# A selective-scan layer between two quantised feed-forward layers: its small stages in another order, D x on TensorE, the first statistics on ScalarE

## What was changed

D x is no longer a DVE step of the gate: POOL makes eight diagonal matrices of D once, and PE adds D x as the first matmul of each sum. The mean and variance of the first norm are no longer taken by two DVE instructions but by two ACT passes with accumulation. The relu part of softplus is written into u's buffer in place of a tile of its own, and softplus has one step a slot. The projection's fills are two and five slots apart in turn, their copies and the convolution taps follow two and three slots after. SiLU of x and of z share four slots a block, where each had three slots of its own. The transposes of the second norm go to bank xb. Adding the bias, rounding and dequantising on POOL, and the stages behind the scan, have new slots.

```diff
-AHEAD = -15
+AHEAD = -17
 X_LOAD, X_STATS, X_RSTD, X_QUANT, X_TRANS, X_EVAC, X_FFN, X_RES, X_SQUARE, X_RSTD2, X_NORM2, X_STORE, X_TRANS2, X_EVAC2 = (
-    AHEAD + i for i in (0, 2, 3, 4, 8, 9, 10, 13, 14, 14, 15, 16, 16, 17))
+    AHEAD + i for i in (0, 2, 3, 4, 8, 9, 10, 12, 13, 14, 15, 16, 16, 18))
+X_ROUND, X_DEQUANT = (AHEAD + i for i in (7, 7))
+X_BIAS = [AHEAD + PRE_STEP * j + i for j, i in enumerate((10, 6, 6, 6))]
-IN_SLOT = [24, 28, 31, 35, 38, 42, 45, 49, 29, 33, 36, 40, 43, 47, 50, 54]
+IN_SLOT = [24, 26, 31, 33, 38, 40, 45, 47, 28, 30, 35, 37, 42, 44, 49, 51]
+IN_EVAC, TAPS, Z_EVAC = 2, 3, 2
-SILU_SLOT = [37, 37, 37, 47, 47, 47, 53, 53]
-Z_SILU_SLOT = [6, 6, 6, 11, 11, 11, 18, 18]
-PROJ_SLOT = [45, 46, 46, 48, 49, 50, 54, 54]
+SILU = {29: ("y4", "y5", "y6", "y7", "x0"), 36: ("x1", "x2", "z0", "z1"), 43: ("x3", "x4", "z2", "z3"), 51: ("x5", "x6", "x7")}
+PROJ_SLOT = [44, 44, 46, 46, 48, 53, 53, 53]
-PARAM_SLOT, DT_SLOT = 56, 59
+PARAM_SLOT, LOAD_SLOT, DT_SLOT = 55, 56, 58
...
-DT_ADD_SLOT, U_SLOT = 61, 62
+DT_ADD_SLOT, U_SLOT = 60, 61
+SOFTPLUS = {0: (1,), 1: (2,), 2: (3,), 3: (4,)}
+ADD_Q, U_Q, DECAY_Q = 4, 5, 6
...
+            for k in range(CH):
+                pool.tensor_scalar(d_diag[:, k, :], ident[:, :], d_par[:, k:k + 1], None, ALU.mult)\
+                    .then_inc(pool_consts, 1)
...
+            def pre_total(t, x):
+
+                base = t * PRE_SHIFT
+                wait(act, pre.trans, t)
+                act.activation(pre.q[:, :], x[:, :], ACT.Identity, accum_out=pre.total[:, :]).then_inc(pre.act, 1)
+                act.wait_ge(pre.act, base + PRE_TOTAL)
+                act.activation(pre.minus_mean[:, :], pre.total[:, :], ACT.Copy, scale=-1.0 / DM).then_inc(pre.act, 1)
+
+            def pre_squares(t, x):
+
+                act.wait_ge(pre.act, t * PRE_SHIFT + PRE_MEAN)
+                act.activation(pre.q[:, :], x[:, :], ACT.Square, bias=pre.minus_mean[:, :],
+                               accum_out=pre.squares[:, :]).then_inc(pre.act, 1)
...
+                todo = [w for w in SILU.get(m, ()) if (scan if w[0] == "y" else pre_on)]
+                for w in todo:
...
+                if todo:
+                    act.preload_act_table_set(EXP_LN)
...
             def add_pair(b, pair):
 
                 k, i = divmod(pair % SLOTS, PAIRS)
                 if i == 0:
-                    wait(pe, gate_dve, (b * CH + k) * 2)
+                    pe.wait_ge(xc_ready, b * CH + k + 1)
+                    wait(pe, gate_dve, b * CH + k)
+                    pe.matmul(ys[:, :], d_diag[:, k, :], xc(b % B_SZ, k), start=True, stop=False)
...
-            def moments(f, x, base):
-                dve.bn_stats(f.stats[:, :], x[:, :]).then_inc(f.dve, 1)
-                yield
-                wait(dve, f.dve, base + STATS)
-                dve.bn_aggr(f.mv[:, :], f.stats[:, :]).then_inc(f.dve, 1)
-                yield
...
             def gate(g, k, par):
 
-                y, x, z = ys[:, :], xc(par, k), zs[par % 2][:, k, :]
+                z = zs[par % 2][:, k, :]
                 dve.wait_ge(summed, (g + 1) * PAIRS)
-                dve.wait_ge(xc_ready, g + 1)
-                dve.scalar_tensor_tensor(out=y, in0=x, scalar=d_par[:, k:k + 1], in1=y, op0=ALU.mult,
-                                         op1=ALU.add).then_inc(gate_dve, 1)
-                yield
-                dve.wait_ge(gate_dve, 2 * g + 1)
                 dve.wait_ge(zs_ready, g + 1)
-                dve.tensor_tensor(z, y, z, ALU.mult).then_inc(gate_dve, 1)
+                dve.tensor_tensor(z, ys[:, :], z, ALU.mult).then_inc(gate_dve, 1)
                 yield
```

More of the change, by code:

```diff
@@ L38 @@
 TINY = 1e-30
-AHEAD = -15
+AHEAD = -17
 X_LOAD, X_STATS, X_RSTD, X_QUANT, X_TRANS, X_EVAC, X_FFN, X_RES, X_SQUARE, X_RSTD2, X_NORM2, X_STORE, X_TRANS2, X_EVAC2 = (
-    AHEAD + i for i in (0, 2, 3, 4, 8, 9, 10, 13, 14, 14, 15, 16, 16, 17))
+    AHEAD + i for i in (0, 2, 3, 4, 8, 9, 10, 12, 13, 14, 15, 16, 16, 18))
+X_ROUND, X_DEQUANT = (AHEAD + i for i in (7, 7))
 PRE_STEP = 7
-IN_SLOT = [24, 28, 31, 35, 38, 42, 45, 49, 29, 33, 36, 40, 43, 47, 50, 54]
+X_BIAS = [AHEAD + PRE_STEP * j + i for j, i in enumerate((10, 6, 6, 6))]
+IN_SLOT = [24, 26, 31, 33, 38, 40, 45, 47, 28, 30, 35, 37, 42, 44, 49, 51]
+IN_EVAC, TAPS, Z_EVAC = 2, 3, 2
 IN_TURN = [sorted(IN_SLOT).index(m) for m in IN_SLOT]
-SILU_SLOT = [37, 37, 37, 47, 47, 47, 53, 53]
-Z_SILU_SLOT = [6, 6, 6, 11, 11, 11, 18, 18]
-PROJ_SLOT = [45, 46, 46, 48, 49, 50, 54, 54]
+SILU = {29: ("y4", "y5", "y6", "y7", "x0"), 36: ("x1", "x2", "z0", "z1"), 43: ("x3", "x4", "z2", "z3"), 51: ("x5", "x6", "x7")}
+PROJ_SLOT = [44, 44, 46, 46, 48, 53, 53, 53]
 W_SLOT = (0, 23)
-PARAM_SLOT, DT_SLOT = 56, 59
-Y_LOAD, Y_OUT, Y_RES, Y_SQUARE, Y_RSTD, Y_QUANT, Y_TRANS, Y_EVAC, Y_FFN, Y_LAST, Y_STORE = (
-    5, 3, 7, 9, 10, 12, 16, 17, 17, 19, 20)
+PARAM_SLOT, LOAD_SLOT, DT_SLOT = 55, 56, 58
+Y_LOAD, Y_OUT, Y_RES, Y_SQUARE, Y_RSTD, Y_QUANT, Y_TRANS, Y_EVAC, Y_FFN = (
+    4, 3, 6, 8, 9, 11, 15, 16, 17)
+Y_ROUND, Y_DEQUANT, Y_BIAS = 14, 14, 16
 POST_STEP = 8
+Y_LAST = [18, 26, 35, 43]
+Y_STORE = [m + 1 for m in Y_LAST]
 OUT_PARTS = 2
-DT_ADD_SLOT, U_SLOT = 61, 62
+DT_ADD_SLOT, U_SLOT = 60, 61
+SOFTPLUS = {0: (1,), 1: (2,), 2: (3,), 3: (4,)}
+ADD_Q, U_Q, DECAY_Q = 4, 5, 6
 SUMS = [(-1,), (), (0, 1), (2,), (3,), (4,), (5,), (6,)]
@@ L66 @@
 SHARED = 4
-STATS, MOMENTS, ABSMAX, RSCALE = range(1, 5)
+ABSMAX, RSCALE = range(1, 3)
 PRE_DVE = RSCALE
@@ L72 @@
 POST_DVE = POST_RSCALE
-BIASED, SCALE, ROUNDED, DEQUANT = range(1, 5)
+SCALE, ROUNDED, DEQUANT = range(1, 4)
 FFN_POOL = DEQUANT
-PRE_MEAN, PRE_LN, PRE_ROOT, PRE_SHIFT = range(1, 5)
+PRE_TOTAL, PRE_MEAN, PRE_SQUARES, PRE_LN, PRE_ROOT, PRE_SHIFT = range(1, 7)
 POST_MEAN, POST_SQUARES, POST_LN, POST_ROOT, POST_SHIFT = range(1, 6)
@@ L96, with __init__ @@
 class Ffn:
-    def __init__(self, sb, sem, name, own_q, two_pass):
+    def __init__(self, sb, sem, name, own_q):
         f32 = mybir.dt.float32
@@ L105, in __init__ @@
         self.qT = sb(f"{name}_qT", [P, KM, P], f32)
[L106 to L115, removed]
+        columns = sb(f"{name}_columns", [P, 6], f32)
+        self.minus_mean, self.ln_var, self.rstd, self.shift, self.total, self.squares = (
+            columns[:, i:i + 1] for i in range(6))
         self.act = sem(f"{name}_act")
@@ L122, in __init__ @@
         self.pool = sem(f"{name}_pool")
+        self.biased = sem(f"{name}_biased")
         self.trans = sem(f"{name}_transposed")
@@ L132, in __init__ @@
         self.x, self.xn = x, xn
[L133 to L139, removed]
+        columns = sb("mid_columns", [P, 10], f32)
+        self.total, self.squares, self.minus_mean, self.gain = (columns[:, i:i + 1] for i in range(4))
+        self.ln_vars, self.roots, self.shifts = (columns[:, i:i + 2] for i in (4, 6, 8))
         self.dve = sem("mid_dve")
@@ L173, in build @@
         d_par = sb("d_par", [P, CH])
[L174 to L177, removed]
+        d_diag = sb("d_diag", [P, CH, P])
+        constants = sb("constants", [P, 4])
+        ln_eps, ln_rms_eps, minus_tiny, reset = (constants[:, i:i + 1] for i in range(4))
         b_all = sb("b_all", [P, NS, BT])
@@ L284, in xc_free @@
         def xc_free(g, c):
-            return (g - (1 if c < SHARED else 2) * CH + 1) * 2
+            return g - (1 if c < SHARED else 2) * CH + 1
         def in_bank(c):
@@ L396, in post_part @@
                     sp.dma_start(post.x[j % 2][:, :], skip_d[pb % SKIPS, j]).then_inc(skip_loaded[j % 2], 16)
-                j = tile_starting(m, Y_STORE, POST_STEP)
-                if j is not None:
+                if m in Y_STORE:
+                    j = Y_STORE.index(m)
                     wait(sp, post_last, pb * TILES + j + 1)
@@ L404, in slot @@
                     sp.dma_start(w_out[:, :, :], w_out_d.rearrange("(c p) n -> p c n", p=P)).then_inc(w_out_loaded, 16)
-                if scan and m + SLOTS - PARAM_SLOT - 2 < PAIRS:
-                    c_load(b, m + SLOTS - PARAM_SLOT - 2)
+                if scan and m + SLOTS - LOAD_SLOT - 2 < PAIRS:
+                    c_load(b, m + SLOTS - LOAD_SLOT - 2)
                 for part in pre_parts(b, par, m, pre_on, ahead_on):
@@ L507, in pre_part @@
                 if j is not None:
-                    add_bias(pre, nb * TILES + j, pre.x[j % 2])
                     block_scale(pre, (nb * TILES + j) * PRE_DVE + ABSMAX)
-                j = tile_starting(m, X_QUANT + 3, PRE_STEP)
+                j = tile_starting(m, X_ROUND, PRE_STEP)
                 if j is not None:
                     t = nb * TILES + j
-                    wait(pool, pre.trans, t)
-                    round_and_dequantise(pre, t, t * PRE_DVE + RSCALE)
+                    round_quotient(pre, t, t * PRE_DVE + RSCALE)
+                j = tile_starting(m, X_DEQUANT, PRE_STEP)
+                if j is not None:
+                    wait(pool, pre.trans, nb * TILES + j)
+                    dequantise(pre, nb * TILES + j)
+                if m in X_BIAS:
```

(71 more changed lines are left out.)

45 lines of the change are left out of this document (21 added, 24 removed).

## The computation

```python
x = x + 0.5 * ffn(layernorm(x))            # first feed-forward
x = x + mamba(layernorm(x))                # selective scan
x = x + 0.5 * ffn(layernorm(x))            # second feed-forward

def ffn(x):      # both operands rounded to an fp6 grid in blocks of 32
    return dequant(quant(x)) @ dequant(quant(weight)).T + bias

def mamba(x):    # D_INNER = 1024, D_STATE = 16, D_CONV = 4
    xz = rmsnorm(x) @ W_in
    x_proj, z = split(xz)
    xc = silu(causal_depthwise_conv(x_proj))
    dt_raw, Bp, Cp = split(xc @ W_x)
    dt = softplus(dt_raw * w_dt + b_dt)
    # for every time step, channel and state:
    h = exp(dt * A) * h + dt * Bp * xc
    y = sum_over_states(h * Cp) + xc * D_param
    return (y * silu(z)) @ W_out + x
```

## Baseline

| | before |
|---|---|
| median of 3 runs | 4509.39 us (4508.8 to 4510.2) |
| the profiled execution: time | 4512.92 us |
| the profiled execution: span | 4509.6 us |
| granted TensorE clock, mean | 0.931 |
| PE busy | 3828.4 us (85%) |
| DVE busy | 4190.0 us (93%) |
| ACT busy | 3109.1 us (69%) |
| POOL busy | 3576.7 us (79%) |

### Its profile

The page is one execution under the profiler, slowest core; times in us unless marked ns, Lnnn a source line. Parts: engine busy times, 40 slices in busy tenths (PEclk is TensorE's granted clock), DMA queues, the critical chain, the costliest instruction groups (busy, mean ns, idle before and its releaser), DMA issues. The chain is left out here.

```text
span 4509.6 us, 36981 instructions
## 1 busy us (share of the span) xinstructions
PE 3828.4 (85%) x8720; PEld 1617.5 (36%) x8720; DVE 4190.0 (93%) x3437; ACT 3109.1 (69%) x6741; POOL 3576.7 (79%) x2651
## 2 busy tenths in 40 slices
PE   5678998989889898988979889798988979899766
PEld 2233433434333343433434333343433334343322
DVE  2599999999999999999999999999999999999994
ACT  3676767677686776768677676766767677676652
POOL 1487887878888888888878888888888888788793
PEclk7898999989999899999989999999999989899889
DMA  2302012130211213012121301213021121301200
GB/s 70 113 26 106 28 36 101 43 106 28 99 40 42 99 38 106 30 51 90 38 104 35 111 24 40 99 40 106 32 75 63 43 98 38 108 28 34 87 14 14
DMA packets 126153, 279.89 MB, mean 62 GB/s; under 512 B 23392, under 2 KB 23392, under 8 KB 125936
## 3 DMA queue, kind: packets, MB, share of 16 engines
q1 hardware_dynamic: 125936, 277.54, 18.5%
HBM read 242.85 MB, written 34.64 MB: 62 GB/s over the span
## 5 line engine op out<-in xcount | busy, mean ns | idle before, releaser
L501 POOL TENSOR_TENSOR bx<-u,b_all 128x1024 f32<-128x1024 f32 x1024 | 2411.0, 2358 | 633.7 <-DVE hs L1126 607.2
L1126 DVE TENSOR_TENSOR_SCAN hs<-hs,bx 128x1024 f32<-128x1024 f32 x1024 | 2343.8, 2289 | 63.1 <-ACT hs L667 48.1
L857 PE MATMUL ys<-prod,ident 128*128 128x512 f32 x3584 | 1760.6, 629 | 274.5 <-DVE prod L1103 193.6
L667 ACT ACTIVATE hs<-dt,neg_a 128x512 f32<-128x512 f32 x2048 | 1331.8, 682 | 33.1
L1103 DVE TENSOR_TENSOR prod<-hs,c_all 128x1024 f32<-128x1024 f32 x1024 | 1245.6, 1216 | 36.3 <-issue 21.5
L857 PEld LDWEIGHTS ys<-prod,ident 128*128 128x128 f32 x3584 | 687.0, 199 | 1233.5 <-issue 777.5
L663 ACT ACTIVATE states<-hs 128x2 f32<-128x2 f32 x1022 | 170.9, 167 | 915.2 <-DVE prod L1103 911.9
L817 PE MATMUL pre_bank<-xnT,w_in 128*128 128x512 f32 x1024 | 469.6, 602 | 2.1 <-ACT zs L740 2.1
L817 PE MATMUL xb<-xnT,w_in 128*128 128x512 f32 x1024 | 465.2, 597 | 3.9 <-ACT zs L740 2.1
L817 PE MATMUL post_bank<-w_out,zs 128*128 128x512 f32 x1024 | 460.5, 593 | 5.3 <-DVE post_x L992 2.9
L817 PE MATMUL pre_bank<-ffn_wT,pre_qT 128*128 128x512 f32 x512 | 305.5, 753 | 113.9 <-ACT xnT L719 112.2
(11 more groups left out here) (118 smaller groups left out, 3528.8 us busy)
## 6 DMA issues: line engine op xcount, KB each, us to landing
w_in<-in_L_attn_W_in SPq DMA_DIRECT2D x256, 256.0 KB, 2.6
b_all<-params_d SPq DMA_DIRECT2D x128, 512.0 KB, 7.2
c_all<-params_d SPq DMA_DIRECT2D x128, 512.0 KB, 7.1
pre_x<-in_L_attn_x SPq DMA_DIRECT2D x64, 256.0 KB, 2.8
skip_d<-pre_l SPq DMA_DIRECT2D x64, 256.0 KB, 2.0
post_x<-skip_d SPq DMA_DIRECT2D x64, 256.0 KB, 2.7
out_dram<-post_x SPq DMA_DIRECT2D x64, 256.0 KB, 2.1
dt_raw<-params_d SPq DMA_DIRECT2D x16, 256.0 KB, 3.5
```

The lines of the kernel that those rows point to most:

```text
L501: pool.tensor_tensor(bx[:, (m + 1) % 2, :, :], u[:, k % 2, :].rearrange("p (o t) -> p o t", o=1).to_broadcast((P, 2, BT)), b_all[:, 2 * q: ...
L667: act.activation(hs[:, n % RING, h, :], dt[:, k % 2, :], ACT.Exp, scale=neg_a[:, k, 2 * q + h:2 * q + h + 1]).then_inc(decay_ready, 1)
L857: ins = pe.matmul(ys[:, :], ident[:, :], prod[:, pair % PRODS, h, :], start=i + h == 0, stop=i + h == PAIRS)
L1126: dve.tensor_tensor_scan(hs[:, m % RING, :, :].rearrange("p h t -> p (h t)"), hs[:, m % RING, :, :].rearrange("p h t -> p (h t)"), bx[:, m ...
```

## Measured

The edit saved 3.4% of the run time.

| | before | after |
|---|---|---|
| median | 4509.5 us (4508.8 to 4510.2, 4 runs) | 4355.0 us (4354.2 to 4356.0, 4 runs) |
| ratio | 1 | 0.9658 (95% interval 0.9641 to 0.9674) |
| span of the profiled execution | 4509.6 us | 4354.3 us |
| granted TensorE clock, mean | 0.931 | 0.971 |
| DVE busy / idle (span less busy) | 4190.0 / 319.6 us | 4043.2 / 311.1 us |

The change saves 154.5 us. VectorE lost 146.8 us of busy time and stands idle 8.5 us less.

A forecast was written before the change was run, and what follows sets the result against it. The prediction took VectorE, busy 97% of a steady stretch, to bound the kernel. Taking 148.0 us of D x and first statistics off it gave 4509.4 - 148.0 = 4361.4, so 4362 us was forecast, between 4325 and 4415.

The forecast's parts named there:

- VectorE is the bound: Whole kernel: VectorE sets the time, busy 776.54 us of a steady 800 us, ahead of TensorE at 702.04.
- What leaves VectorE leaves the end almost one for one, 148.0 us: VectorE's line: removing D x (46.8 + 46.7 us) and the first statistics (43.0 + 11.5) shortens the kernel by 148.0 us.
- The remaining work is moved between slots: VectorE's other work: nothing is added, only moved between slots, with no term in the sum.
- The other engines have room: Per 800 us, TensorE has some 98 us free and ScalarE 222 for the moved work; GpSimd's work is unchanged.
- fewer table changes: ScalarE: the change needs fewer table changes; no size was given and they were left out of the sum.
- 128 matmuls, 80.5 us: TensorE: D x adds 128 matmuls of a form taking 629 ns, 80.5 us in all.
- ScalarE's two passes: First statistics on ScalarE: two passes for each of 64 tiles, 87 us before their small reads.
- The waits for the decays stay at 48.1 us: VectorE's waits for ScalarE's decays: 48.1 us, taken as unchanged though they might shrink or grow.
- The five-tile bursts of SiLU: Bursts overrun ScalarE's slack in two slots; 64 hold the scan 2.6 us each: 166 us, 4527 us; slower 0.07.

The follow-up runs named there:

- the offload alone: The kernel before with D x on TensorE and the first statistics on ScalarE, every stage at its old slot: 4566.4 us, ratio 1.0125.
- the order alone: The kernel after with D x and the first statistics back on VectorE, keeping the new slots and bank: 4461.4 us, ratio 0.9893.

## Looking back

### Why the number was right and its sum was not

The main cause of the gain of 154.5 us is that VectorE, the engine that is busy 97% of a steady stretch, lost 146.8 us of busy time without waiting longer in its place (idle 319.6 us before, 311.1 after). That second half was not given. With the offload alone, at the old slots, the kernel took 4566.4 us, 56 us more than before: VectorE's idle time rose to 495.6 us. Two things brought it down again. With the transposes of the second norm sent to another bank, and nothing else, that kernel took 4456.9 us, 109.5 us less; the new slots took off the other 101.9 us, to 4355.0. The other way round, the new kernel with the stages ahead of the scan put back to their old slots and their old bank took 4561.6 us, and the gain was gone.

- *VectorE is the bound.* Right: 776.54 us busy of 800 before, 774.89 after.
- *What leaves VectorE leaves the end almost one for one, 148.0 us.* This is the step that failed. The work did leave (146.8 us of busy time), but its worth hung on the order: a loss of 56 us in the old one, a gain of 106 us in the new (4461.4 us with the order alone, 4355.0 with both). In the new order D x was worth 73.9 of its 93.5 us, and the statistics 32.5 of 54.5. Counted ahead of the order, the offload cost 56 us and the order gave 211. For D x the missing 20 us stand as a wait of the gate for TensorE's sums: 28.9 us against 9.2 with D x on VectorE. For the statistics, VectorE's busy time fell by only 41.2 us (4178.0 to 4136.8), since neighbours overlap in it (shown below), and its idle time rose by 8.8 us.
- *The remaining work is moved between slots* (taken as worth nothing). Wrong by 49 us: the new order alone took 4461.4 us against 4510.1. That the forecast of 4362 us lay 7 us from the result is luck, two errors that cancel: with the order counted first, 42 us too much for the offload and 49 too little for the order.
- *The other engines have room.* Right as a mean over a stretch, wrong for the moment. TensorE and ScalarE had 98 and 222 us free in 800, but the room did not lie in the slots where the work was put. With the offload alone, at the old slots, a second statistics pass of 0.71 us stood ahead of ScalarE's copy of a PSUM bank (where matmuls leave their results). TensorE waits for that copy, because the first feed-forward's products and the second norm's transposes shared the bank. The wait was there before (3.41 us, and 3.45 with the offload), but counted from the block's start the products began 0.95 us later, the D x matmul put the scan's sums behind them off by as much again, and VectorE was there 1.17 us sooner: its wait for the sums grew from 1.37 to 4.43 us a block. Sending those transposes to another bank, and nothing else, took that kernel from 4566.4 to 4456.9 us. The Trainium skill (Perfetto Trace Analysis, Optimizing Tensor Performance, Matmuls) says that independent groups of matmuls should rotate through different PSUM banks, so that the evacuation of one (its copy out) overlaps the next; the 109.5 us agree with it.
- *The slots.* In the new kernel, old front slots with the new bank took 4454.0 us, 99 us more than the new kernel as it is. SiLU of z at its old slots, in six groups a block and not four, took 4442.7 us, 87.7 us more. Two groups fewer a block are 62 table loads fewer on ScalarE, 79.5 us at 1283 ns each (193 before, 131 after): the prediction named these fewer table changes and left them out of its sum. With the offload alone ScalarE's busy time rose by 86.9 us (3109.1 to 3196.0), with the whole change by 14.4 (to 3123.5). Softplus at its old slots took 4353.1 us: no difference. The costs of the undone parts overlap and can't be added.
- *128 matmuls, 80.5 us.* Mis-sized: 145.4 us (76.8 + 68.6). The row of the sums counts 3584 where the program issues 1792 matmuls: each float32 matmul is two instructions, so one costs about 1760.6 / 1792 = 0.98 us, not 0.63. Neither figure is in the sum. ScalarE's two passes were forecast at 87 us and took 85.0 (45.3 + 39.7), with 24.0 us of accumulator reads.
- *The waits for the decays stay at 48.1 us.* They fell to 22.3 us, and the scan's waits for POOL rose from 13.6 to 60.0 us. The five-tile bursts of SiLU, named as the strongest way to a slower kernel, did not bite at their new slots; six groups of up to three, some of them at the old slots, did (4442.7 us).

Where the gain lies within a block, the windows of one block show: its first 24 slots, the next 32 with the projection and convolution, the last 8. Of the kernel before:

```profile
973.03:1071.18 98.15, 84.69 (x208) 38.30 (x208) 93.67 (x81) 82.09 (x185) 81.12 (x66) 0.93 0.11 36
1071.18:1210.05 138.87, 128.22 (x292) 53.11 (x292) 135.31 (x110) 93.52 (x196) 117.45 (x84) 0.98 0.12 36
1210.05:1242.05 32.00, 23.57 (x44) 9.01 (x44) 31.79 (x27) 18.07 (x40) 24.80 (x18) 0.79 0.77 265
```

Of the kernel with the offload alone:

```profile
984.15:1087.35 103.20, 89.34 (x212) 40.46 (x213) 90.48 (x74) 84.06 (x192) 81.19 (x66) 0.90 0.10 34
1087.35:1225.85 138.50, 130.42 (x303) 54.47 (x301) 131.78 (x105) 95.37 (x203) 117.24 (x84) 0.99 0.12 37
```

Of the kernel after:

```profile
937.65:1029.36 91.71, 84.81 (x210) 37.44 (x210) 89.83 (x73) 69.09 (x168) 79.26 (x64) 0.98 0.11 39
1029.36:1166.93 137.57, 130.42 (x302) 54.56 (x303) 131.60 (x105) 103.48 (x214) 118.48 (x85) 0.99 0.12 39
1166.93:1197.21 30.28, 21.71 (x49) 8.11 (x47) 30.14 (x24) 21.81 (x52) 26.31 (x19) 0.94 0.83 270
```

The middle, where the fills every two slots and the later copies act, moved by 1.3 us a block, the last 8 slots by 1.7. The first 24 gave 6.4 us; in them VectorE was idle 4.5 us before (98.15 less 93.67), 12.7 us with the offload alone (103.20 less 90.48), and 1.9 us after. ScalarE has 13 us less to do there (82.09 to 69.09), since SiLU of z has left it, with six table loads.

Still open: the fills and copies of the projection and the slots of the output stages were not put back by themselves, so their share of the 49 us isn't known. The other bank was not tried without the offload, nor D x or the statistics alone at the old slots, so it isn't known which of the two met the bank's chain harder, or what the bank is worth by itself. Whether the place of the SiLU groups or their number counts is not told apart. Nor was it tried what makes the scan wait 60.0 us for POOL. POOL now stands 205.1 us ahead of its block scale; before it stood 27.4 us there and 130.5 us ahead of the bias, which was then added first, and that may be it.

### What to carry to other kernels

An engine at 97% is worth relieving, but where every engine runs one list in order, ask in which slot the moved work lands and which copy or release stands behind it there; a mean of free time over 800 us says nothing on that. Before trusting "busy time taken off the bound", look for the bank or buffer that two stages share: here one bank decided 108 us. And when a change has two halves, run each alone: the forecast was within 0.2% of the time and had both halves wrong.

### What was not expected of the hardware

- TensorE did 128 matmuls more in nearly the same busy time (3828.4 and 3835.3 us). The products of the first feed-forward took 753 ns each before and 621 ns after, as the idle time ahead of them fell from 113.9 to 21.2 us, and the mean granted clock rose from 0.931 to 0.971, so that more of the span ran at the upper of its two levels (1.2 and 2.4 GHz). The clock went with TensorE's waits and not with the number of matmuls: with the offload alone and 135.2 us of such waits it was 0.929, and TensorE's busy time rose by 108.5 us (to 3936.9). The three kernels in which the two stages share a bank have the three lowest clocks, 0.929 to 0.934; those with the other bank have 0.951 to 0.971. One block of the offload alone shows it close up: TensorE stood 4.01 us and then 3.45 us for copies, with 1.12 us of work between, and its granted clock was 0.50 (the lower level) from 992.65 to 1001.65 us and 0.98 in the 6 us behind, which it worked through without a break.
- The times of VectorE's lines add up to about 4398 us before, its busy time is 4190.0 us: neighbours overlap. In the timeline of the offload alone a scan of 2.30 us starts at 998.60 and the next instruction at 1000.81, 0.09 us before its end. The Trainium skill (Perfetto Trace Analysis, Optimizing Scalar/DVE Operations) says that the write-acknowledgement part of a profiled latency overlaps with the next instruction; the overlap agrees, though no run here shows that it is the acknowledgement. So an instruction that leaves such a chain can bring less than its row says: 41.2 us of busy time for the statistics' 54.5 us of rows, and the new order alone took 12.0 us off VectorE's busy time (4190.0 to 4178.0) with the same work in it.
